# A retention layer and a ternary MLP on eight cores: four layer-norm statistics merged into two column tiles, and one direct pair fewer in the first projection

## The chip, the cores and the metric

The kernel runs on the 8 cores of one Trainium2 chip. Each core takes one of the eight sequences (2048 tokens of 1024 features) and does the whole layer for it; the cores exchange nothing. The time is that of the slowest core, in microseconds (us).

## What is computed

For each sequence x (2048 x 1024), cut to what matters:

```python
qkv = x @ Wqkv.T + b                      # 16 heads of 64; k scaled by 1/8
for t in range(L):                        # retention, as a scan over tokens
    state = g * state + outer(v_t, k_t)
    y_t = state @ q_t
x = layernorm(x + y @ out_w.T + out_b)
h = silu((x @ w1.T) * s1) * ((x @ w2.T) * s2)   # 1024 -> 4096
h = gelu((h @ h1.T) * s1h)                      # 4096 -> 4096
h = gelu((h @ h2.T) * s2h)                      # 4096 -> 4096
x = layernorm(x + (h @ w3.T) * s3)              # 4096 -> 1024
```

The layer norm is over the 1024 features, eps 1e-5, without scale and shift.

## The kernel before, in words

Activations lie transposed: features on the 128 partitions, tokens along the free axis. The tokens go in four **windows** w of 512. The unit of TensorE's work in the first part is a **dense tile**: eight matmuls of 128 x 512 that accumulate in one PSUM bank. `tile_order` writes the order of all dense tiles by hand. Each tile has a number d, a bank (`bank_of`) and a counter `ev[bank]`, which the engine that reads the bank raises. Inside the windows the banks go round three (d % 3), because the retention holds the other five: 3 and 4 for scores, 5 for the output y (`YB`), 6 for the state update (`KVB`), 7 for transposed keys. Ahead of `AFTER` lie the windows; from `AFTER` to `ENDS[0]` the tiles go round all eight banks in the order `RING`, counted back from `ENDS[0]`, so that the last tile has bank 5 and the last but one bank 4.

A window has four **steps** cl, one for each chunk c of 128 tokens. On TensorE a step is: `scores(c, 0)`, `ktrans(c)`, some dense tiles, `yout(c, 0)`, `kvout(c)`, `scores(c, 1)`, more dense tiles, `yout(c, 1)`. `FILLS[w][cl]` says how many dense tiles go where (n0 + n1 ahead of `yout(c, 0)`, n2 + n3 behind `scores(c, 1)`). `yout` and `kvout` use 64-column tiles with `tile_position=(0, p0)` (L863, L875); `scores` uses 64-row tiles (L831). VectorE does in a step: `qscale`, `mask(c, 0)`, `kscale`, its share of the dense tiles (it reads the v and op tiles, and of the u tiles every second one), `mask(c, 1)`, `state_decay`, `state_add`, and again dense tiles. ScalarE reads the q and k tiles and every first u tile (Silu), and copies y (`y_store`) and the state (`state_cast`). Each engine goes through its own list strictly in order.

Beside the retention of window w lie the tiles of the next projections (q, k, v), the output projection `op` of window w - 1, and its **layer norm** n = w - 1: ScalarE's `stat_src` makes bf16 copies and squares of the eight rows; the dense tiles `lm` and `lq` (L811) multiply them by a 128 x 128 matrix of 1/1024, which leaves the mean and the mean of squares on all partitions; VectorE copies the mean, squares it (`mean_of`, `var_of`) and subtracts; ScalarE's `rstd` makes exp(-0.5 ln(var + eps)) with a table load for Ln and Exp; VectorE's `mean_rstd` and `apply` normalise the rows (two operations a row, L1955 and L1959). In windows 1 and 2 lm and lq lie near the start of step cl = 2, in window 3 as its first tiles. The fourth norm (n = 3) has its statistics behind the windows, ahead of eight last u tiles.

The first projection of the MLP (`u`) runs twice, for two halves tb of 1024 tokens. Its 16 output pairs i come in two forms. For i < `WFROM[tb]` they are **direct**: eight dense tiles, 64 matmuls, with weights loaded by `panel`. For the others `pair(tb, i)` (L947) forms the 2 x 2 block product with **seven products** instead of eight, 56 matmuls of 512 columns, with blocks loaded by `pair_blocks`; VectorE sums weights (`weight_sums`) and combines products, ScalarE copies three products to memory (L2443) before TensorE may add to their banks. Pair i starts in banks 4 and 5 if 15 - i is even, in 0 and 1 if odd. Groups of seven products over 4096 features follow (h1, h2, w3), most of the time.

Queues: GpSimd issues the weight loads in order, each behind the semaphore of the tile that frees its place; SyncE issues x rows again for the residual and stores the normalised windows.

## Time and profile before

| | us |
|---|---|
| median of 3 runs (lowest, highest) | 2442.27 (2441.49, 2444.35) |
| the profiled execution's own time | 2442.52 |
| its span, slowest core (all cores) | 2441.0 (2437.1 to 2441.0) |
| TensorE busy | 2410.9 (99%) |
| VectorE busy | 1760.0 (72%) |
| ScalarE busy | 625.1 (26%) |
| TensorE's mean granted clock | 0.998 |

All durations below are of the profiled execution's slowest core. A matmul's own duration in the profile (379 ns) is longer than the distance to the next, as they are pipelined; distances between starts are what counts.

### The profile page before, as it was taken

To read this page: it belongs to the slowest core of one execution; us is meant where nothing else is said; L and a number is where in the kernel's file an instruction comes from. 1 tells how busy PE (TensorE), PEld (TensorE's weight loads), DVE (VectorE), ACT (ScalarE), POOL (GpSimd) and SP (SyncE) were. 2 spreads that over 40 slices of the span, in tenths; PEclk is the share of its full clock that TensorE was granted. 3 is DMA by queue.
4 is the path that set the end of the run, shared out by engine and by line. 5 is a ranking of instruction groups with operands and counts; after the bars stand their busy time and mean duration, and the time that the engine had idled before them with its cause. 6 is when DMAs were issued, how large, how long until landed. Compare 5 with 4: busy or idle time off the path is not lost.

```text
span 2441.0 us, 39496 instructions; the slowest of 8 cores (2437.1 to 2441.0 us)
## 1 busy us (share of the span) xinstructions
PE 2410.9 (99%) x13428; PEld 1248.4 (51%) x13428; DVE 1760.0 (72%) x2342; ACT 625.1 (26%) x1063; POOL 258.3 (11%) x448
## 2 busy tenths in 40 slices
PE   8999999999999999999999999999999999999998
PEld 3544444445555545555544444455555445555446
DVE  3566657777787766878766798767787657878675
ACT  4343434521111111211111344311111111211113
POOL 2000002200000100100100122100000101000010
PEclk9999999999999999999999999999999999999999
DMA  9554457845655666565576688455655666565672
GB/s 152 97 104 78 88 130 103 114 72 88 118 91 101 106 145 112 91 110 102 89 162 127 107 133 124 75 98 93 116 91 105 142 109 107 91 115 96 120 153 91
DMA packets 131877, 265.10 MB, mean 109 GB/s; under 512 B 9442, under 2 KB 80482, under 8 KB 131044
## 3 DMA queue, kind: packets, MB, share of 16 engines
q0 software_dynamic: 88768, 205.55, 53.6%
q1 hardware_dynamic: 42916, 57.02, 7.3%
q8 instruction: 116, 1.90, 0.3%
q14 instruction: 77, 0.63, 0.1%
HBM read 440.79 MB, written 27.26 MB: 192 GB/s over the span
## 4 chain that ended last, share of the span: by engine, by line
PE 95%; DMA 1%; DVE 1%; issue 1%; POOL 1%; ACT 0%; DVEq 0%; ACTq 0%; POOLq 0%
PE PS L1110 34%; PE PS L998 21%; PE PS L947 12%; PE PS L1089 6%; PE PS L1045 6%; PE PS L785 3%; PE PS L821 3%; PE PS L802 2%; PE PS L1159 2%; PE PS L793 1%; DMA PB<-wc 1%; PE PS L1223 1%; PE PS L811 1%; PE PS L909 1%; PE PS L863 0%
## 5 line engine op out<-in xcount | busy, mean ns | idle before, releaser
L1110 PE MATMUL PS<-R,PB 128*128 128x512 bf16 x2784 | 626.4, 379 | 0.0
L1110 PEld LDWEIGHTS PS<-R,PB 128*128 128x128 bf16 x2784 | 272.0, 98 | 296.3
L998 PE MATMUL PS<-R,PB 128*128 128x512 bf16 x1600 | 349.6, 379 | 0.0
L998 PEld LDWEIGHTS PS<-R,PB 128*128 128x128 bf16 x1600 | 156.3, 98 | 188.4
L2262 ACT ACTIVATE R<-TMPA,CFS 128x512 bf16<-128x512 f32 x123 | 85.9, 718 | 257.9 <-DVE TMPA L1724 129.0
L1379 DVE TENSOR_TENSOR PB<-PB 128x2048 bf16<-128x2048 bf16 x41 | 50.1, 1222 | 86.0 <-DMA PB<-h1p 40.9
L1110 PE MATMUL PS<-R 128*128 128x512 bf16 x480 | 108.5, 379 | 0.0
L705 POOL DMA_DIRECT2D PB<-h2p x96 | 51.0, 534 | 534.6 <-PE PS L1089 318.1
L1110 PE MATMUL PS<-X1T,PB 128*128 128x512 bf16 x480 | 107.5, 380 | 0.0
L705 POOL DMA_DIRECT2D PB<-h1p x92 | 48.8, 533 | 516.0 <-PE PS L1089 305.7
L696 POOL DMA_DIRECT2D PB<-w x100 | 70.2, 703 | 244.4 <-PE PS L947 192.3
L947 PE MATMUL PS<-R,PB 128*128 128x512 bf16 x400 | 94.5, 379 | 0.0
L2443 ACT COPY R<-PS 128x512 f32<-128x512 f32 x150 | 85.3, 585 | 32.8 <-PE PS L947 32.6
L998 PE MATMUL PS<-X1T,PB 128*128 128x512 bf16 x400 | 89.0, 379 | 0.0
L2262 ACT ACTIVATE R<-PS,CFS 128x512 bf16<-128x512 f32 x64 | 42.9, 688 | 179.7 <-DVE PS L1685 118.8
L2262 ACT ACTIVATE X1T<-PS,CFS 128x512 bf16<-128x512 f32 x64 | 43.0, 688 | 179.0 <-DVE PS L1685 118.9
L821 PE MATMUL PS<-X1T,PB 128*128 128x512 bf16 x384 | 84.7, 379 | 3.3 <-DVE R L1337 1.9
L785 PE MATMUL PS<-X1T,PB 128*128 128x512 bf16 x384 | 85.6, 380 | 0.0
L2450 ACT ACTIVATE R<-R,CFS 128x512 f32<-128x512 f32 x75 | 53.9, 721 | 118.7 <-DVE R L2115 118.7
L1384 DVE TENSOR_TENSOR PB<-PB 128x2048 bf16<-128x2048 bf16 x68 | 81.0, 1218 | 0.0
L2115 DVE TENSOR_TENSOR R<-PS,R 128x512 f32<-128x512 f32 x75 | 51.6, 688 | 38.9 <-PE PS L947 37.3
L1357 DVE TENSOR_TENSOR PB<-PB 128x2048 bf16<-128x2048 bf16 x52 | 63.5, 1221 | 17.3 <-PE PS L1045 9.4
(342 smaller groups left out, 3898.3 us busy)
## 6 DMA issues: line engine op xcount, KB each, us to landing
PB<-h2p POOLq DMA_DIRECT2D x96, 512.0 KB, 8.0
PB<-h1p POOLq DMA_DIRECT2D x92, 512.0 KB, 8.2
PB<-w POOLq DMA_DIRECT2D x100, 256.0 KB, 6.3
R<-h1p POOLq DMA_DIRECT2D x36, 512.0 KB, 9.2
R<-h2p POOLq DMA_DIRECT2D x32, 512.0 KB, 10.0
spd<-R SPq DMA_DIRECT2D x54, 256.0 KB, 10.9
R<-spd SPq DMA_DIRECT2D x7, 1792.0 KB, 13.3
PB<-w3p POOLq DMA_DIRECT2D x24, 512.0 KB, 12.2
```

The source lines that it names most:

```text
L696: g.dma_start(out=ublock(tb, i, role), in_=src[:, :, int(role[2]) - 1, :]).then_inc(d_u[role][i % 2], 16)
L705: g.dma_start(out=unit(unit_of(tb, i, role)), in_=block_of(kind, m, role)).then_inc(d_a[role][i % 2], 16)
L785: mm = t.matmul(bank, qkwt(ot, c), xs(w, c), start=(c == 0), stop=(c == 7))
L821: mm = t.matmul(bank, unit(4 + k % 4, wi * 1024 + c * 128, 128), x1(tb, th, c), start=(c == 0), stop=(c == 7))
L947: mm = t.matmul(bank, a[:, w, c * 128:c * 128 + 128], x, start=(c == 0 and k in (1, 7, 2)), stop=(c == 3), skip_group_check=True)
L998: mm = t.matmul(bank, unit(u, c * 128, 128), opnd(kind, tb, o, c), start=(c == 0 and k < 3), stop=(c == 15), skip_group_check=True)
L1045: mm = t.matmul(bank, s, x, start=(q == 0 and k in (1, 2, 7)), stop=(q == 7), skip_group_check=True)
L1089: mm = t.matmul(bank, s, x, start=(q == 0 and k in (1, 7)), stop=(q == 7), skip_group_check=True)
L1110: mm = t.matmul(bank, unit(u, c * 128, 128), opnd(kind, tb, o, c), start=(c == 0 and role[0] == "S"), stop=(c == 15), skip_group_check=True)
L1384: v.tensor_tensor(a, unit(unit_of(tb, g, one)), a, ALU.subtract).then_inc(v_s, 1)
L2262: s.activation(dst, src, AF.Gelu, scale=cf(name, ot, 1)).then_inc(s_g, 1)
L2443: s.copy(fbuf(tb, buf[w]), B if product == 7 else L).then_inc(s_w, 1)
```

## The change

Three edits. (1) For n = 0 to 3, `lm` and `lq` become one dense tile `ls`: the 16 matmuls stay, but each is 64 columns wide; the mean goes to partitions 0 to 63 of the bank, the mean of squares to 64 to 127, with `tile_position` (0, 0) and (0, 64) in turn. ScalarE's `mean_square` squares and copies the mean from the bank, VectorE subtracts on 64 partitions, and `rstd` fills both halves with two Exp and a copy. In the windows ls moves between `yout(c, 0)` and `kvout(c)` of step cl = 2; VectorE's `mean_rstd` and `apply` move one or two places back; the last ls is the last tile before the pairs. (2) `WFROM[0]` goes from 6 to 5: the first half has five direct pairs and eleven of seven products. (3) The four waits for the end of the retention, ahead of the tiles behind the windows, become one wait by bank at each of the first eight tiles.

```diff
-         [(2, 2, 2, 2), (2, 2, 2, 2), (3, 2, 2, 2), (2, 2, 2, 2)],
-         [(2, 2, 2, 2), (2, 2, 2, 2), (3, 2, 2, 2), (2, 2, 2, 2)],
-         [(2, 2, 2, 2), (2, 2, 2, 2), (3, 2, 2, 2), (3, 2, 2, 2)]]
+         [(2, 2, 2, 2), (2, 2, 2, 2), (2, 2, 2, 2), (2, 2, 2, 2)],
+         [(2, 2, 2, 2), (2, 2, 2, 2), (2, 2, 2, 2), (2, 2, 2, 2)],
+         [(2, 2, 2, 2), (2, 2, 2, 3), (2, 2, 2, 2), (2, 2, 2, 2)]]
-WFROM = (6, 1)
+WFROM = (5, 1)
@@ tile_order
-            tiles += q[:1] + op + q[1:] + v[:2] + stat + v[2:] + k_tiles(w + 1)
+            tiles += q[:1] + op + q[1:] + v[:4] + stat + v[4:] + k_tiles(w + 1)
-            tiles += op + u0[:8] + stat + u0[8:24]
+            tiles += op + u0[:12] + stat + u0[12:24]
-    tiles += u0[:4] + [("op", 3, oc) for oc in range(8)] + u0[4:16] + [("lm", 3), ("lq", 3)] + u0[16:]
+    tiles += u0[:4] + [("op", 3, oc) for oc in range(8)] + u0[4:16] + [("ls", 3)] + u0[16:]
@@ tensor: dense
                     for c in range(8):
-                        mm = t.matmul(bank, ONESM, ln_b(n, c) if kind == "lm" else ln_q(n, c),
-                                      start=(c == 0), stop=(c == 7))
+                        for p0, row in ((0, ln_b(n, c)), (64, ln_q(n, c))):
+                            mm = t.matmul(bank[p0:p0 + 64, :], ONESM[:, p0:p0 + 64], row, start=(c == 0), stop=(c == 7),
+                                          tile_position=(0, p0), skip_group_check=True)
@@ tensor: end of the retention
+            def retention_done(bank):
+                if bank in (3, 4):
+                    t.wait_ge(v_m, 2 * NCH)
+                elif bank == 5:
+                    t.wait_ge(s_y, 2 * NCH)
+                elif bank == 6:
+                    t.wait_ge(v_st, NCH)
+                elif bank == 7:
+                    t.wait_ge(v_kw, NCH)
...
-            t.wait_ge(v_m, 2 * NCH)
-            t.wait_ge(s_y, 2 * NCH)
-            t.wait_ge(v_st, NCH)
-            t.wait_ge(v_kw, NCH)
             for d in range(AFTER, ENDS[0]):
+                if d < AFTER + 8:
+                    retention_done(BANK[d])
                 dense(d)
@@ tensor: a step
-                    for d in range(d, d + n0 + n1):
+                    stat = w > 0 and cl == 2
+                    for d in range(d, d + n0 + n1 - stat):
                         dense(d)
                     yout(c, 0)
+                    if stat:
+                        d += 1
+                        dense(d)
                     kvout(c)
@@ vector: dense_out
+                elif kind == "ls":
+                    n = tl[1]
+                    v.wait_ge(p_dn, d + 1)
+                    v.wait_ge(s_st, 2 * n + 2)
+                    var = var_of(n)[0:64, :]
+                    v.tensor_sub(var, bank[64:128, :], var).then_inc(done, 1)
@@ vector: a step
-                    if ln and cl == 2:
-                        mean_rstd(w - 1)
+                    if ln and cl == 3:
+                        apply(w - 1, 4, 6)
                     mask(c, 1)
+                    if stat:
+                        d += 1
+                        dense_out(d)
                     state_decay(c)
                     state_add(c)
-                    if ln and cl == 2:
-                        apply(w - 1, 0, 2)
                     if ln and cl == 3:
                         apply(w - 1, 6, 8)
                     for d in range(d + 1, d + 1 + n2):
                         dense_out(d)
                     if ln and cl == 2:
-                        apply(w - 1, 2, 4)
+                        mean_rstd(w - 1)
+                        apply(w - 1, 0, 2)
                     for d in range(d + 1, d + 1 + n3):
                         dense_out(d)
                     if ln and cl == 2:
-                        apply(w - 1, 4, 6)
+                        apply(w - 1, 2, 4)
@@ scalar
+            def mean_square(n):
+                d = AT[("ls", n)]
+                bank = PS[BANK[d]][:]
+                s.wait_ge(p_dn, d + 1)
+                if n > 0:
+                    s.wait_ge(v_nrm, 8 * n)
+                s.activation(var_of(n)[0:64, :], bank[0:64, :], AF.Square).then_inc(s_st, 1)
+                s.copy(mean_of(n)[0:64, :], bank[0:64, :]).then_inc(s_st, 1)
             def rstd(n):
+                if n < 4:
+                    s.wait_ge(*evac(AT[("ls", n)]))
+                    var = var_of(n)[0:64, :]
+                    s.activation(var, var, AF.Ln, bias=cf("eps")[0:64, :]).then_inc(s_ln, 1)
+                    s.copy(mean_of(n)[64:128, :], mean_of(n)[0:64, :])
+                    s.wait_ge(s_ln, n + 1)
+                    s.activation(rstd_of(n)[0:64, :], var, AF.Exp, scale=-0.5)
+                    s.activation(rstd_of(n)[64:128, :], var, AF.Exp, scale=-0.5).then_inc(s_rs, 1)
+                    return
@@ scalar: a step
-                    if ln and cl == 2:
-                        rstd(w - 1)
                     for d in range(d + 1, d + 1 + n1):
                         dense_out(d)
...
                     y_store(c, 0)
+                    if ln and cl == 2:
+                        mean_square(w - 1)
+                        rstd(w - 1)
                     for d in range(d + 1, d + 1 + n2):
                         dense_out(d)
```

Behind the windows ScalarE does `mean_square(3)` and `rstd(3)` where `rstd(3)` was. VectorE's `u_stage` counts its rows of `apply` from the last statistics tile; as no u tile follows it any more, all eight rows of n = 3 go into `pair_out`, one to a pair.

## Rows read from the trace of the kernel before

**Rows 1.** The page: the span, and the busy time of each engine.

```profile
span 2441.0 us, 39496 instructions; the slowest of 8 cores (2437.1 to 2441.0 us)
PE 2410.9 (99%) x13428; PEld 1248.4 (51%) x13428; DVE 1760.0 (72%) x2342; ACT 625.1 (26%) x1063; POOL 258.3 (11%) x448
```

**Rows 2.** TensorE's waits: who was waited for, us in total, times, longest.

```profile
PE PS L821 <- DVE R L1337: 1.9, 2, 1.1
PE PS L793 <- DVE R L1309: 1.4, 2, 0.7
PE PS L821 <- ACT R L2423: 1.4, 1, 1.4
PE PS L947 <- ACT R L2443: 1.1, 1, 1.1
...
PE PS L811 <- ACT R L2217: 0.3, 1, 0.3
```

**Rows 3.** Busy time by stretch: one seven-product pair of the first half.

```profile
435.84:447.93 12.09, 12.09 (x58) 5.46 (x57) 9.10 (x15) 6.07 (x10) 2.81 (x4) 1.00 0.65 89
```

**Rows 4.** Timeline, TensorE, window 1: start, us, engine, line, operation, count, [idle before].

```profile
156.40 0.39 PE L857 MATMUL PS<-R 128*128 128x128 bf16 x4
156.72 0.41 PE L863 MATMUL PS<-R 128*64 128x128 bf16 x8
156.97 0.42 PE L875 MATMUL PS<-R 128*64 128x64 bf16 x16
...
157.65 5.35 PE L793 MATMUL PS<-R,X1T 128*128 128x512 bf16 x24
163.71 1.89 PE L793 MATMUL PS<-R,X1T 128*128 128x512 bf16 x8 [0.71 <-DVE R L1309]
```

**Rows 5.** Timeline, VectorE, window 1: two rows of apply, then v tiles.

```profile
160.47 1.29 DVE L1955 TENSOR_TENSOR R<-R,VRS 128x512 f32<-128x512 f32 x2
...
162.87 1.28 DVE L1309 TENSOR_TENSOR R<-PS,TMPA 128x512 bf16<-128x512 f32 x2
```

**Rows 6.** Timeline, TensorE and VectorE, window 3.

```profile
297.89 5.35 PE L821 MATMUL PS<-X1T,PB 128*128 128x512 bf16 x24
303.96 1.89 PE L821 MATMUL PS<-X1T,PB 128*128 128x512 bf16 x8 [0.72 <-DVE R L1337]
...
298.07 0.69 DVE L1976 TENSOR_TENSOR R<-PS,R 128x512 bf16<-128x512 f32 x1 [0.32 <-PE PS L831]
```

**Rows 7.** Timeline behind the last statistics: TensorE, VectorE, ScalarE.

```profile
372.26 13.98 PE L821 MATMUL PS<-X1T,PB 128*128 128x512 bf16 x64
...
372.60 0.69 DVE L1330 TENSOR_TENSOR VRS<-PS,VRS 128x512 f32<-128x512 f32 x1 [0.24 <-PE PS L811]
...
373.37 1.28 ACT L2221 ACT_TABLE_LOAD   x1 [5.29 <-DVE VRS L1330]
374.66 0.72 ACT L2221 ACTIVATE VRS<-VRS,CFS 128x512 f32<-128x512 f32 x1
375.47 0.63 ACT L2223 ACTIVATE VRS<-VRS 128x512 f32<-128x512 f32 x1
376.12 1.28 ACT L2209 ACT_TABLE_LOAD   x1
```

**Rows 8.** Timeline, ScalarE and TensorE, in the second pair.

```profile
402.21 2.52 ACT L2443 COPY R<-PS 128x512 f32<-128x512 f32 x5
...
403.03 1.89 PE L947 MATMUL PS<-PB,R 128*128 128x512 bf16 x8 [1.08 <-ACT R L2443]
```

**Rows 9.** DMA issues at 325 and at 369 us: count, size, us to landing.

```profile
PB<-w POOLq DMA_DIRECT2D x1, 512.0 KB, 16.9
...
PB<-w POOLq DMA_DIRECT2D x4, 256.0 KB, 8.0
```

**Rows 10.** Weight loads by form: count, busy us, mean ns.

```profile
L857 PEld LDWEIGHTS PS<-R 128*128 128x128 bf16 x64 | 4.9, 98 | 3.8
L863 PEld LDWEIGHTS PS<-R 128*64 128x64 bf16 x256 | 8.1, 109 | 3.3
```

More of the change, by code:

```diff
@@ L154, in tile_order @@
         op = [("op", w - 1, oc) for oc in range(8)]
-        stat = [("lm", w - 1), ("lq", w - 1)]
+        stat = [("ls", w - 1)]
         if w == 0:
@@ L276, in build @@
         v_tt, v_sw, v_w, v_g, s_w, s_si = sem("v_tt"), sem("v_sw"), sem("v_w"), sem("v_g"), sem("s_w"), sem("s_si")
+        s_st = sem("s_st")
         v_s, v_c, v_t, v_r, v_ac, v_q = (
@@ L510, in wt_count @@
         def wt_count(k):
-            return k // 4 + 1 if k < 32 else WFROM[0] // 2 + (k - 32) // 4 + 1
+            return k // 4 + 1 if k < 32 else (2 * WFROM[0] + 3 - k % 4) // 4 + (k - 32) // 4 + 1
         def staged(g):
@@ L802, in dense @@
                         mm = t.matmul(bank, w2(c, oc * 128, 128), yw(w, c), start=(c == 0), stop=(c == 7))
-                elif kind in ("lm", "lq") and tl[1] >= 4:
+                elif kind in ("lm", "lq"):
                     n = tl[1]
@@ L806, in dense @@
                     mm = t.matmul(bank, ONESF, (ACC if kind == "lm" else ACCQ)[n % 2], start=True, stop=True)
-                elif kind in ("lm", "lq"):
+                elif kind == "ls":
                     n = tl[1]
@@ L1317, in dense_out @@
                                            ).then_inc(done, 1)
+                elif kind == "ls":
+                    n = tl[1]
[3 more added lines that the diff above has]
+                    v.tensor_sub(var, bank[64:128, :], var).then_inc(done, 1)
                 elif kind == "lm":
@@ L1320, in dense_out @@
                     v.wait_ge(p_dn, d + 1)
-                    if 0 < n < 4:
-                        v.wait_ge(v_nrm, 8 * n)
                     v.tensor_copy(mean_of(n), bank).then_inc(done, 1)
@@ L1328, in dense_out @@
                     v.wait_ge(p_dn, d + 1)
-                    v.wait_ge(v_sq, n + 1)
+                    v.wait_ge(v_sq, n - 3)
                     v.tensor_sub(var_of(n), bank, var_of(n)).then_inc(done, 1)
@@ L2036, in _ @@
                     kscale(c)
-                    for d in range(d, d + n0 + n1):
+                    stat = w > 0 and cl == 2
+                    for d in range(d, d + n0 + n1 - stat):
                         dense_out(d)
-                    if ln and cl == 2:
-                        mean_rstd(w - 1)
+                    if ln and cl == 3:
+                        apply(w - 1, 4, 6)
                     mask(c, 1)
+                    if stat:
+                        d += 1
+                        dense_out(d)
                     state_decay(c)
                     state_add(c)
-                    if ln and cl == 2:
-                        apply(w - 1, 0, 2)
                     if ln and cl == 3:
@@ L2154, in u_stage @@
             def u_stage(tb, first, last, todo):
-                stat = AT[("lq", 3 if tb == 0 else 5)]
+                stat = AT[("ls", 3) if tb == 0 else ("lq", 5)]
                 for d in range(first, last):
@@ L2516, in _ @@
                     todo = 0
-                elif tl[0] == "lq":
+                elif tl[0] == "ls":
+                    mean_square(3)
                     rstd(3)
```

## The prediction

> **What bounds the kernel now.** I read the page first, then the waits of TensorE, then its timeline, then the timelines of the two engines that release it. The page: TensorE is busy 2410.9 of 2441.0 us [rows 1]. Its waits: between 140 and 410 us there are five that matter here, 6.1 us together [rows 2]; the others of the list lie at the program's start (first loads) and in its last products, and the change touches neither. The steady state: one seven-product pair (56 matmuls of 512 columns) lasts 12.09 us at a granted clock of 1.00, the 2.4 GHz level, so a matmul takes 12.09 / 56 = 0.216 us and a tile of eight 1.73 us; VectorE is busy 9.10 us of it [rows 3]. So a matmul slot that goes is time that goes, as long as the stage in which it goes has no new wait.
>
> **The sum, part by part.** I write E for the moment at which the eight slots of a merged statistics tile end.
>
> *Merged statistics.* Four times, lm and lq (16 matmuls, 3.45 us) become ls: again 16 matmuls of 512 columns, but 64 output columns wide and in two column tiles. Where such pairs stand in the trace (L863), eight matmuls of 128 columns begin at 156.72 and the next group at 156.97: 0.25 us [rows 4]. A quarter of 0.216, 0.054 us, is what one such matmul streams, so in sequence they would take 0.43. The two tiles do run side by side. Nothing shows it for 512 columns; the bounds are no gain (16 slots, 3.45 us) and half (8 slots, 1.73 us). I take half, as a pair at 128 columns takes 0.25 / 4 = 0.06 us, about the streaming of one of them, and longer streams give the loads more cover, not less. Gain 1.73 x 4 = 6.91 us; bounds 0 and 6.91. The four full-width ones ahead (L857) begin at 156.40, 0.32 us before L863, and stream 4 x 0.054 = 0.22: a change of tiling costs 0.10 us [rows 4]; in the windows ls lies between yout and kvout, both in the same tiling, so none is added; the last ls, between u tiles and a pair, adds two, 0.2 us. The Trainium skill says that a change of tiling mode drains the engine (TensorEngine Tiling (Array Packing), Tiling Modes); the 0.10 us agrees.
>
> *One direct pair fewer.* i = 5 of the first half goes from eight direct tiles (64 matmuls) to a seven-product pair (56): 8 x 0.216 = 1.73 us gained.
>
> *Windows 1 and 2: the second half of step cl = 2.* Before, VectorE does the rstd product, mask, decay, add and four operations of apply ahead of the v tiles; v5 is read at 162.87 instead of on its arrival [rows 5], and TensorE, which has three banks, resumes at 163.71 after 24 matmuls from 157.65: 6.06 - 5.18 = 0.88 us lost; the same again in window 2 (the second of the two waits) [rows 2, 4]. After, by the same durations: ls ends at 155.3, kvout and scores at 156.0, mask to 157.5, the subtraction to 158.2 (ScalarE's square and copy, 1.2 us, are done by 156.9, so VectorE doesn't wait for them), decay and add to 159.6, v4 and v5 by 160.8. v7 is free to start at 161.3 on v4's bank. The applies now follow, 2.4 us for two rows [rows 5], and v6, v7 are read by 165.2; the k tile that needs v6's bank comes at 166.0. The rest of apply moves into cl = 3: mask and kscale end at about 171.2, and kvout wants them at 171.6, the tightest place (0.4 us spare; if it fails the price is the deficit, some tenths, twice). Gain 0.88 x 2 = 1.76 us; bounds 0 and 1.76.
>
> *Window 3.* The tiles are u tiles, whose first half goes through ScalarE with Silu. Removed: two waits for VectorE's L1337, 1.9 us idle together [rows 2], with 0.17 each for the modelled end of the last matmul (at the first, 303.96 - 297.89 - 24 x 0.216 = 0.89 where the row says 0.72 [rows 6]), and 0.46 (idle 0.3 [rows 2] and the same allowance) at lm for the squares, since ls comes later behind them: 2.7 us. Added: ls needs ScalarE's square and copy; VectorE's subtraction stands behind mask(c, 1), which starts at E + 0.9 (kvout and scores 0.7, then 0.18 [rows 6]) and lasts 1.2, so it starts at E + 2.1. Then, from the subtraction's start: the table load 0.77 later, Ln 1.29 behind that, 0.6 for Ln, 0.6 each for the added copy and one Exp, 0.65 to the load back, which lasts 1.3 [rows 7]. The Silu of u12 starts at E + 2.1 + 0.77 + 1.29 + 3 x 0.6 + 0.65 + 1.3 = E + 7.9. What waits on TensorE for an operation of ScalarE starts 0.8 after that operation's start [rows 8]: E + 8.7. Before, the rstd stood behind u8's Silu with more tiles between; now u12, 13, 14 give cover only to E + 0.7 + 3 x 1.73 = E + 5.9, as u15 takes u12's bank. New stall 2.8 us (0 if ScalarE's loads cost less than shown, 4 if the state cast gets in between). VectorE catches up in it. Net of waits: 2.8 - 2.7 = 0.1 us more.
>
> *End of the windows.* The four waits ahead of all tiles become one by bank. But 25 tiles follow, so the first has bank 5, and bank 5 waits for the last y_store, which is what TensorE waited for before, 1.4 us [rows 2]. Costed at nothing gained; at most 0.5.
>
> *The last ls and the first pair.* Before, eight u tiles stood behind the statistics, and the first pair (i = 6) used banks 0 and 1. Now ls is the last tile, in bank 5, and the first pair, i = 5, starts in banks 4 and 5. What reads a bank starts 0.34 us behind the slots that fill it (372.26 to 372.60 [rows 7]). ScalarE: square from E + 0.35, copy to E + 1.5; VectorE's subtraction E + 1.6 to 2.3; the second product starts at E + 2.5 instead of 0.96: stall 1.55. Then rstd(3) stands ahead of the pair's copies on ScalarE: load E + 2.4, Ln 3.7, copy 4.3, two Exp to 6.0, first copy 6.05 to 6.63, third product pair at E + 6.9 [rows 7, 8], which without that would be at 5.1: 1.8. Together 3.3 us lost; bounds 1.5 (rstd hidden) and 5. The pair's blocks are loaded once panel 7 is read, nine tiles or 15.5 us ahead of it; four such loads landed in 8.0 us at the median [rows 9], so they are there. Gone is the stall in the second pair, where ScalarE's copies came late, idle 1.08 [rows 8], with 0.17 as above 1.25 us; its cause, VectorE held by six rows of apply and by blocks that landed late, is gone, since the blocks of pair 6 are asked for 2 us earlier against its start and one row of apply goes with each pair. Those eight rows cost 1.4 us each beside 9.10 busy of 12.09 [rows 3]: hidden. SyncE's store of window 3 waits for the eighth row, which now comes in the eighth pair; SyncE's next work is in the h1 groups, three pairs (36 us) later: hidden too.
>
> *Sum:* 6.91 + 1.73 (matmuls) + 1.76 (windows 1, 2) - 0.1 (window 3) - 0.2 - 3.3 + 1.25 (end of the u tiles) = 8.05, say 8.0 us. The profiled execution took 2442.5 us, the span and 1.5 us around it; the median of the runs is 2442.3, so 0.2 less. 2442.3 - 8.0 = 2434.3 us.
>
> **The rivals.**
> (1) *The new stalls hardly come.* If ScalarE's chain is shorter than I make it or the banks come free otherwise, up to 2.8 + 3.3 us return: 2428 to 2431. For: all of it is a sum of single latencies. Against: the table loads are in the rows, and both waits are on named banks.
> (2) *More waits than I found.* kvout at the start of cl = 3, the u tile behind the 2.8 us stall, blocks of pair 5 late by some us (one panel beside a store took 16.9 us [rows 9]): 3 to 7 us more, 2437.5 to 2441. For: VectorE has 0.4 us spare at one place in each of three windows. Against: a wait that delays TensorE gives VectorE the time back.
> (3) *The change doesn't do what it says:* at 512 columns the two tiles take turns, so ls costs 3.45 us again. The sum is 8.0 - 6.9 = 1.1: 2441.2. Against it is the row of L863.
> (4) *Slower:* the tiles take turns and the weight loads show too. A load for a 64-column tile takes 0.109 us, a full one of twice the columns 0.098 [rows 10]; if each of the 64 stood uncovered, 64 x 0.109 = 7.0 us are added to (3): 2442.3 - 1.1 + 7.0 = 2448. It decides against the change from 1.1 / 64 = 17 ns uncovered per load. Against it: at 128 columns two loads of 0.109 us go with each pair of 0.06 us, so they are covered even there. The Trainium skill names the danger: column tiling excludes the fast weight load (TensorEngine Tiling (Array Packing), Gotcha 2: Feature Incompatibilities); the longer load of half as many columns agrees with that, the pace of L863 says that it costs nothing.
>
> **How the numbers follow.** Forecast, 2431 to 2437.4: 0.58. (1), 2428 to 2431: 0.14. (2): 0.15. (3): 0.06. (4): 0.04. Something on the slow side outside these, 0.03. What a measurement of this kernel tells from no change is about 0.2%, 4.9 us, so under 2437.4 counts as faster: 0.58 + 0.14 = 0.72; same 0.15 + 0.06 = 0.21; slower 0.07. The range leaves out the lower half of (1) and all from (3) on: 2429.5 to 2440.5.
>
> **What would show it.** (a) ls: 16 matmuls and 1.7 us to the next group; 3.5 says (3). (b) No wait of L793 for L1309 in windows 1 and 2. (c) In window 3 one wait for ScalarE's Silu of about 2.8 us three u tiles behind ls, none for L1337. (d) The 1.4 us wait for the last y_store still there. (e) At the first pair two waits, about 1.5 for the subtraction and 1.8 for ScalarE's copy, and none in the second. (f) From there to the end the same distances as before. The forecast is wrong if (a) fails, or if (b) to (e) sum to something else by over 3 us.

## The result, and the profile after

The median of eight runs of the changed kernel is 2435.48 us, the kernel before took 2443.05 in the same comparison, 7.6 us more. In some executions of either kernel the cores of one die ran at a lower clock (2715 to 2809 us here), and ratios are of the others alone. The ratio is 0.9971, with a 95% interval of 0.9961 to 0.9981: 0.29% or 7.1 us less, between 4.6 and 9.5; 8.0 us had been forecast, and 2434.3 us. These runs show a gain and can't tell 7 us from 8; what is said below of single microseconds rests on the profiles.

The page of the changed kernel, as in [rows 1] (the profiled execution itself took 2434.9 us, 1.5 more than its span):

```profile
span 2433.4 us, 39547 instructions; the slowest of 8 cores (2429.0 to 2433.4 us)
PE 2403.4 (99%) x13420; PEld 1246.2 (51%) x13420; DVE 1761.8 (72%) x2344; ACT 636.6 (26%) x1085; POOL 260.1 (11%) x450
```

Eight matmuls fewer in number, 7.5 us less of busy TensorE. Its idle time is the same as before in sum (2433.4 - 2403.4 = 30.0 us, before 30.1), but other waits make it up. TensorE's waits after, on the slowest core (3): who was waited for, us in total, times, longest; the list as in [rows 2], with line numbers shifted by the new code (L821 is now L823, L947 is L949, L1337 is L1356, L2423 is L2464, L2443 is L2484, L1330 is L1338).

```profile
PE PS L823 <- ACT TMPA L2231: 3.0, 1, 3.0
PE PS L949 <- ACT R L2484: 2.8, 2, 1.9
...
PE PS L949 <- DVE VRS L1338: 1.3, 1, 1.3
PE PS L823 <- ACT R L2464: 1.0, 1, 1.0
```

All waits for VectorE in windows 1 to 3 are gone (L1309 twice and L1337 twice in [rows 2]). Three new ones stand there: 3.0 us for a Silu in window 3, and 1.3 and 1.9 for the last statistics at the first pair. The eight cores agree on these three to 0.1 us; only core 3 has the second wait in the row of L2484.

The statistics themselves, window 1, TensorE's timeline (columns as in [rows 4]):

```profile
152.52 0.39 PE L859 MATMUL PS<-R 128*128 128x128 bf16 x4
152.84 0.41 PE L865 MATMUL PS<-R 128*64 128x128 bf16 x8
153.09 0.38 PE L813 MATMUL PS<-X1T,CBS 128*64 128x512 bf16 x1
153.09 0.38 PE L813 MATMUL PS<-R,CBS 128*64 128x512 bf16 x1
...
154.81 0.42 PE L877 MATMUL PS<-R 128*64 128x64 bf16 x16
155.16 0.40 PE L833 MATMUL PS<-R 64*128 64x128 bf16 x8
155.49 7.08 PE L794 MATMUL PS<-R,X1T 128*128 128x512 bf16 x32
```

A matmul of the mean (from X1T) and one of the mean of squares (from R) start in the same moment or within 0.01 us, eight times over; 16 matmuls last from 153.09 to 154.81, 1.72 us. And the 32 matmuls of four v tiles behind them run without a gap, where before one stood behind 24 [rows 4].

Window 3 on the same core, the first place where TensorE pays for it:

```profile
291.05 0.42 PE L877 MATMUL PS<-R 128*64 128x64 bf16 x16
291.39 0.40 PE L833 MATMUL PS<-R 64*128 64x128 bf16 x8
291.72 5.35 PE L823 MATMUL PS<-X1T,PB 128*128 128x512 bf16 x24
300.07 1.89 PE L823 MATMUL PS<-X1T,PB 128*128 128x512 bf16 x8 [3.00 <-ACT TMPA L2231]
...
303.25 7.07 PE L823 MATMUL PS<-X1T,PB 128*128 128x512 bf16 x32
```

The eight slots of ls end (E) at 291.05. What holds the fourth u tile is this chain on VectorE and ScalarE, timelines of the same core (first column the start; in brackets the idle time before):

```profile
293.22 0.69 DVE L1338 TENSOR_TENSOR VRS<-PS,VRS 64x512 f32<-64x512 f32 x1
```

```profile
291.37 0.59 ACT L2248 ACTIVATE VRS<-PS 64x512 f32<-64x512 f32 x1 [1.20 <-PE PS L813]
291.86 0.57 ACT L2249 COPY MB<-PS 64x512 f32<-64x512 f32 x1
...
293.99 1.28 ACT L2255 ACT_TABLE_LOAD   x1 [1.57 <-DVE VRS L1338]
295.29 0.72 ACT L2255 ACTIVATE VRS<-VRS,CFS 64x512 f32<-64x512 f32 x1
296.04 0.62 ACT L2256 COPY MB<-MB 64x512 f32<-64x512 f32 x1
296.66 0.63 ACT L2258 ACTIVATE VRS<-VRS 64x512 f32<-64x512 f32 x1
297.30 0.63 ACT L2259 ACTIVATE VRS<-VRS 64x512 f32<-64x512 f32 x1
297.95 1.28 ACT L2231 ACT_TABLE_LOAD   x1
299.25 0.69 ACT L2231 ACTIVATE TMPA<-PS,CFS 128x512 f32<-128x512 f32 x1
```

The subtraction starts at E + 2.2, the Silu at E + 8.2, TensorE at E + 9.0. With 0.17 us for the modelled end of the last matmul this wait costs 3.2 us. The second place is the first pair (TensorE, same core):

```profile
363.47 1.04 PE L949 MATMUL PS<-X1T,PB 128*128 128x512 bf16 x4
365.80 1.02 PE L949 MATMUL PS<-X1T,PB 128*128 128x512 bf16 x4 [1.29 <-DVE VRS L1338]
366.66 1.89 PE L949 MATMUL PS<-R,PB 128*128 128x512 bf16 x8
370.42 1.89 PE L949 MATMUL PS<-PB,R 128*128 128x512 bf16 x8 [1.87 <-ACT R L2484]
```

**Two costs that the forecast did not have.** The first is on core 3 alone, in the last pair of the first half. TensorE and VectorE there:

```profile
492.39 1.89 PE L949 MATMUL PS<-PB,R 128*128 128x512 bf16 x8 [0.94 <-ACT R L2484]
```

```profile
487.58 0.69 DVE L2113 TENSOR_TENSOR R<-PB 128x1024 bf16<-128x1024 bf16 x1 [2.10 <-DMA PB<-w]
```

VectorE's weight sum waited 2.1 us for its blocks, and TensorE lost 0.9 behind it. SyncE's store of window 3 (1 MB), issued at 403 to 407 us before, is now issued at 455 to 459, as it waits for the last of the eight rows of `apply`. Block loads follow it. Their landing time, in the issues of 464 to 478 us on core 3, before and then after (count, KB each, median us):

```profile
PB<-w POOLq DMA_DIRECT2D x5, 256.0 KB, 6.2
```

```profile
PB<-w POOLq DMA_DIRECT2D x5, 256.0 KB, 16.0
```

Core 3 is the far end of this: over the eight cores the medians of such issues are 5.9 to 8.4 us before and 9.5 to 16.0 after, and only at 16.0 did TensorE wait.

The second is on five other cores (0, 2, 4, 5 and 7): behind the 3.0 us wait of window 3 TensorE comes back at its lower level. Busy time by stretch, 295 to 310 us (columns as in [rows 3]: PE, PEld, DVE, ACT, POOL, then the granted clock), first core 0, then core 3:

```profile
295.00:310.00 15.00, 11.95 (x70) 5.46 (x69) 11.01 (x17) 7.25 (x11) 0.53 (x1) 0.89 0.39 70
...
295.00:310.00 15.00, 12.00 (x78) 5.79 (x77) 10.27 (x17) 8.60 (x13) 0.53 (x1) 1.00 0.42 71
```

On core 0 the timeline has

```profile
298.68 3.41 PE L823 MATMUL PS<-X1T,PB 128*128 128x512 bf16 x8 [3.00 <-ACT TMPA L2231]
...
303.59 6.85 PE L823 MATMUL PS<-X1T,PB 128*128 128x512 bf16 x31
```

so from the restart to the next u tiles pass 4.91 us, on core 3 (300.07 to 303.25) 3.18. One of the 32 matmuls has no record on core 0, which makes its distance 0.22 too long: 1.5 us are lost to a granted clock that fell from 2.4 to 1.2 GHz. Counted from the restart to the end of the windows, without the wait there, the five cores take 20.50 to 20.65 us and the other three 18.97, so the fall costs 1.5 to 1.7 us, 1.6 in the mean. On core 0 the clock falls 0.3 us ahead of the restart, on the other four 0.2 to 0.6 us behind it. In the kernel before no core's clock falls in this window; its waits there are 1.1 us and less. The Trainium skill describes it (TensorE: Matmul & The Clock Gate, HAM oscillation): a gap in which TensorE idles can send it back to the half clock, and the work behind the gap starts slowly. Core 0 agrees; cores 1, 3 and 6, with the same wait, do not show it.

**The account.** From the scores of step cl = 2 in window 1 to the group behind the first half's pairs, slowest core against slowest core, it is 361.46 us before (core 0) and 354.46 after (core 3): 7.0 less. Core 3's wait in the last pair is 0.94 + 0.17 for the modelled end of a matmul, so without it the difference is 8.1, the sum of the prediction being 8.05. But these are two different cores, and the prediction took the stall in the second pair (1.25 us) from core 0: the kernel before has it on cores 0, 2, 4, 5 and 6 and not on 1, 3 and 7. Each core against itself gives this (us less than before):

| core | measured | 8.05, less what that core shows |
|---|---|---|
| 6 | 8.0 | 8.05 |
| 1 | 6.7 | 8.05 - 1.25 (no stall before) = 6.8 |
| 0, 2, 4, 5 | 6.0 to 6.4 | 8.05 - 1.6 (clock) = 6.4 |
| 3 | 5.6 | 8.05 - 1.25 - 1.1 (blocks) = 5.7 |
| 7 | 5.3 | 8.05 - 1.25 - 1.6 = 5.2 |

So the sum holds to 0.4 us on every core, and the mean is 6.3 less. From there to the end the two slowest cores take 1932.6 and 1932.4 us, the mean of the eight 0.8 less after than before. Of that, 0.6 us is one wait in the last products, 0.9 us before and 0.3 after; its cause is open, as no run looks for it. Over the eight cores the mean distance from the same scores to the end is 2293.5 before and 2286.4 after, 7.1 less.

### The profile page after: what moved, and what is told of

The parts are those of the page before. It is cut to its first block, busy times and chain, and to the rows that moved or that the text cites. A ratio compares the mean times of both kernels' runs of the same rounds, so it can differ in the third digit from the quotient of the medians.

```text
span 2433.4 us, 39547 instructions; the slowest of 8 cores (2429.0 to 2433.4 us)
## 1 busy us (share of the span) xinstructions
PE 2403.4 (99%) x13420; PEld 1246.2 (51%) x13420; DVE 1761.8 (72%) x2344; ACT 636.6 (26%) x1085; POOL 260.1 (11%) x450
## 4 chain that ended last, share of the span: by engine, by line
PE 96%; DMA 2%; ACT 1%; issue 1%; POOL 0%; DVE 0%; DVEq 0%; ACTq 0%; POOLq 0%
PE PS L1112 34%; PE PS L1000 21%; PE PS L949 12%; PE PS L1047 6%; PE PS L1091 6%; PE PS L786 3%; PE PS L823 3%; PE PS L803 2%; PE PS L1161 2%; PE PS L794 2%; DMA PB<-wc 1%; PE PS L1225 1%; PE PS L911 1%; DMA PB<-w 1%; PE PS L865 0%
## 5 line engine op out<-in xcount | busy, mean ns | idle before, releaser
L1112 PE MATMUL PS<-X1T,PB 128*128 128x512 bf16 x480 | 107.5, 379 | 0.0
L949 PE MATMUL PS<-R,PB 128*128 128x512 bf16 x416 | 98.3, 379 | 0.0
L2484 ACT COPY R<-PS 128x512 f32<-128x512 f32 x156 | 88.3, 585 | 30.0 <-PE PS L949 29.6
L1000 PE MATMUL PS<-X1T,PB 128*128 128x512 bf16 x400 | 88.9, 379 | 0.0
L786 PE MATMUL PS<-X1T,PB 128*128 128x512 bf16 x384 | 85.6, 379 | 0.0
L823 PE MATMUL PS<-X1T,PB 128*128 128x512 bf16 x320 | 70.6, 379 | 4.0 <-ACT TMPA L2231 3.0
## 6 DMA issues: line engine op xcount, KB each, us to landing
R<-h1p POOLq DMA_DIRECT2D x36, 512.0 KB, 10.4
```

What stands on the lines that cost most here:

```text
L786: mm = t.matmul(bank, qkwt(ot, c), xs(w, c), start=(c == 0), stop=(c == 7))
L823: mm = t.matmul(bank, unit(4 + k % 4, wi * 1024 + c * 128, 128), x1(tb, th, c), start=(c == 0), stop=(c == 7))
L949: mm = t.matmul(bank, a[:, w, c * 128:c * 128 + 128], x, start=(c == 0 and k in (1, 7, 2)), stop=(c == 3), skip_group_check=True)
L1000: mm = t.matmul(bank, unit(u, c * 128, 128), opnd(kind, tb, o, c), start=(c == 0 and k < 3), stop=(c == 15), skip_group_check=True)
L1112: mm = t.matmul(bank, unit(u, c * 128, 128), opnd(kind, tb, o, c), start=(c == 0 and role[0] == "S"), stop=(c == 15), skip_group_check=True)
L2484: s.copy(fbuf(tb, buf[w]), B if product == 7 else L).then_inc(s_w, 1)
```

## The experiments

All are edits of the changed kernel. Medians stand against its 2435.48 us, ratios against the kernel before; e4, e6, e8, e9 and e12 rest on one run each, without an interval. I also compare the mean span of the eight cores in the profiled execution, 2431.7 us for the changed kernel; in six of its runs it lies between 2431.5 and 2432.3, so a difference of some tenths shows nothing by itself.

**e1_in_turn: the tiles in turn.** Is it the order (left, right, left, right) that makes the pairs overlap?

```diff
-                    for c in range(8):
-                        for p0, row in ((0, ln_b(n, c)), (64, ln_q(n, c))):
+                    for p0, row_of in ((0, ln_b), (64, ln_q)):
+                        for c in range(8):
```

> The changed kernel, but the sixteen matmuls of each merged statistics tile run first all eight of the left column tile, then all eight of the right. If the gain of the merge is that two column tiles stream side by side, each of the four tiles takes 16 slots again, 3.45 us instead of 1.72, and the kernel takes 4 x 1.73 = 6.9 us more than the changed one (2435.5), about 2442.4, beside 2443.0 for the kernel before. If the gain came from the moved work of VectorE or from the narrower matmuls as such, the tile stays at 1.7 us and the time at 2435.5.

Measured: 2439.01, ratio 0.9988 (0.9978 to 0.9998), 3.5 us more than the changed kernel. That is half of the 6.9 expected of tiles that take turns. The timeline of core 2 says why:

```profile
151.52 1.24 PE L813 MATMUL PS<-X1T,CBS 128*64 128x512 bf16 x5
152.39 0.40 PE L813 MATMUL PS<-R,CBS 128*64 128x512 bf16 x1
...
153.92 0.38 PE L813 MATMUL PS<-R,CBS 128*64 128x512 bf16 x1
153.93 0.62 PE L877 MATMUL PS<-R 128*64 128x64 bf16 x13
154.49 0.40 PE L833 MATMUL PS<-R 64*128 64x128 bf16 x8
```

The right tile's first matmul, ninth in the program, starts 0.87 us behind the left tile's first, while the left tile has half of its own to go. From the first matmul of ls to the scores it takes 2.97 us here and 2.07 after, 0.90 more; four times that is 3.6. So here queued matmuls of a free tile go ahead of those of a busy one, and my size for "in turn" was wrong. The Trainium skill says that matmuls start strictly in program order (TensorE: Matmul & The Clock Gate, Part 3); these rows differ, for two column tiles, and the measurement decides.

**e11_one_tile: all in one tile.** Both rows of sums go to the left tile, so the statistics are not the reference's (VectorE adds the left half where it subtracted the right); 16 matmuls of 64 columns remain.

```diff
-                    for c in range(8):
-                        for p0, row in ((0, ln_b(n, c)), (64, ln_q(n, c))):
-                            mm = t.matmul(bank[p0:p0 + 64, :], ONESM[:, p0:p0 + 64], row, start=(c == 0), stop=(c == 7),
-                                          tile_position=(0, p0), skip_group_check=True)
+                    for row_of in (ln_b, ln_q):
+                        for c in range(8):
+                            mm = t.matmul(bank[0:64, :], ONESM[:, 0:64], row_of(n, c), start=(c == 0), stop=(c == 7),
+                                          tile_position=(0, 0), skip_group_check=True)
...
-                    v.tensor_sub(var, bank[64:128, :], var).then_inc(done, 1)
+                    v.tensor_tensor(var, bank[0:64, :], var, ALU.add).then_inc(done, 1)
```

> The changed kernel with all sixteen matmuls of each merged statistics tile in the left column tile, eight for the mean and then eight for the mean of squares into the same 64 partitions, so that no two can stream side by side; VectorE adds on the left half in place of subtracting the halves, so the layer norms' statistics are not those of the reference. The number, width and length of the matmuls are those of the changed kernel. My theory: the run with the two halves in turn took 2.6 instead of 3.45 us a tile only because the queue lets the right tile start beside the left; here a tile takes 3.45 us, and the kernel 4 x 1.73 = 6.9 us more than the changed one: 2442.4, no gain over the kernel before. Rival: matmuls into 64 columns are shorter as such, or the gain is VectorE's order: under 2440.

Measured: ratio 1.0006 (0.9994 to 1.0017), nothing left of the gain. Core 7:

```profile
152.93 1.89 PE L813 MATMUL PS<-X1T,CBS 128*64 128x512 bf16 x8
154.66 1.46 PE L813 MATMUL PS<-R,CBS 128*64 128x512 bf16 x6
155.74 0.22 PE L877 MATMUL PS<-R 128*64 128x64 bf16 x1
155.95 0.38 PE L813 MATMUL PS<-R,CBS 128*64 128x512 bf16 x1
...
156.17 0.62 PE L877 MATMUL PS<-R 128*64 128x64 bf16 x14
156.73 0.40 PE L833 MATMUL PS<-R 64*128 64x128 bf16 x8
```

From the first matmul of ls to the scores it takes 3.80 us, 1.73 more than with two tiles; four times that is 6.9, the term of the sum, measured by its absence. The fastest run, 2441.09, is 6.5 above the changed kernel's fastest, 2434.58. With no parallel tiles the whole change would be worth nothing. It also bears on rival (4): in one tile, too, a matmul takes (154.66 - 152.93) / 8 = 0.216 us, so the loads of 64 columns are covered.

**e9_old_apply: VectorE's order in windows 1 and 2.** `mean_rstd` and two rows of `apply` go back ahead of the v tiles.

```diff
                     state_add(c)
+                    if ln and cl == 2 and w < 3:
+                        mean_rstd(w - 1)
+                        apply(w - 1, 0, 2)
...
-                    if ln and cl == 2:
+                    if ln and cl == 2 and w == 3:
                         mean_rstd(w - 1)
                         apply(w - 1, 0, 2)
```

> The changed kernel, but in windows 1 and 2 VectorE does the rstd product and the first two rows of apply ahead of v4 and v5 again, as the kernel before did. My theory: the idle time for v tiles (0.7 us in each of the two windows of the kernel before, none in the changed one) was VectorE's order; it is back, and longer, since VectorE now waits there for ScalarE's second Exp: 0.7 to 2 us in each of windows 1 and 2, 1.8 to 4 us in all. Rival: it went because the statistics take fewer slots and fewer operations of VectorE, and doesn't come back.

Measured: 2446.57 in one run, 11 us more than the changed kernel and more than the kernel before; the mean span is 9.8 more than the changed kernel's. Waits of TensorE, core 1, then VectorE there:

```profile
PE PS L794 <- DVE R L1324: 7.0, 2, 3.5
```

```profile
159.09 0.69 DVE L1969 TENSOR_TENSOR MB<-MB,VRS 128x512 f32<-128x512 f32 x1 [1.45 <-ACT VRS L2262]
```

The expectation was far too small. The merged tile comes later and has ScalarE's square, copy, Ln and Exps behind it; with the old order VectorE waits for them (1.45 us) while three banks of v tiles stand unread. The clock follows: behind the wait of 3.5 us it is 0.91 in 150 to 170 us on that core, and it falls on seven cores in window 1 and on six in window 2. So the moved `apply` is no extra of the change but its condition: 1.76 us of the gain against before, 10 to 11 against the same kernel without it.

**e3_silu_first: ScalarE's order in window 3.** ScalarE reads the u tile before it starts `rstd`.

```diff
                     if ln and cl == 2:
                         mean_square(w - 1)
+                    if ln and cl == 2 and w < 3:
                         rstd(w - 1)
                     for d in range(d + 1, d + 1 + n2):
                         dense_out(d)
+                    if cl == 2 and w == 3:
+                        rstd(w - 1)
```

> The changed kernel, but in window 3 ScalarE reads u12 (Silu) ahead of the Ln and Exp of the layer norm instead of behind them. My theory: the wait of 3.0 us for that Silu goes, VectorE comes some 0.5 us late once at the start of step cl = 3, so 2.6 us less than the changed kernel: 2432.9. Rival: ScalarE's chain only moves on, and the same 3 us are waited for at the next Silu (u14) or by VectorE: 2435.5.

Measured: ratio 0.9958 (0.9938 to 0.9978), an interval that overlaps the changed kernel's; mean span 2428.7, 3.1 less than the changed kernel. The wait for the Silu is gone on all cores, and the granted clock in its stretch is 1.00 on all eight. A new wait of 0.9 to 1.0 us has come on all of them, here core 5:

```profile
PE PS L877 <- DVE R L2004: 1.0, 1, 1.0
```

kvout at the start of cl = 3 waits for kscale: without the stall VectorE has no time to catch up. By the waits, 3.17 go and 1.1 come in the mean, 2.1 us; with 1.6 of clock on five of eight cores (1.0 in the mean) 3.1. So the clock explains what the waits do not.

**e12_shorter_wait: the wait 0.6 us shorter.** In window 3 ScalarE's copy of the mean's upper half goes behind that Silu.

```diff
+            def mean_half(n):
+                return s.copy(mean_of(n)[64:128, :], mean_of(n)[0:64, :])
...
-                    s.copy(mean_of(n)[64:128, :], mean_of(n)[0:64, :])
+                    if n != 2:
+                        mean_half(n)
...
-                    s.activation(rstd_of(n)[64:128, :], var, AF.Exp, scale=-0.5).then_inc(s_rs, 1)
+                    op = s.activation(rstd_of(n)[64:128, :], var, AF.Exp, scale=-0.5)
+                    if n != 2:
+                        op.then_inc(s_rs, 1)
...
+                    if cl == 2 and w == 3:
+                        mean_half(w - 1).then_inc(s_rs, 1)
```

> The changed kernel, but in window 3 ScalarE's copy of the mean to the upper half comes behind the Silu of u12 instead of ahead of it. The wait of 3.0 us for that Silu should be 2.4 us on every core. In the changed kernel TensorE ran at the lower clock level for some us behind that wait on five of eight cores, which cost 1.7 us each. If the drop hangs on how long the engine idled, it should be on fewer cores here, none perhaps; if it hangs on the place (the load of the chip at that time), on as many.

Measured: 2434.25 in one run, mean span 2430.9, 0.9 lower. The wait is 2.4 us on every core, and four of eight (0, 2, 4, 6) still have 0.89 in the stretch. Core 2:

```profile
297.58 3.36 PE L823 MATMUL PS<-X1T,PB 128*128 128x512 bf16 x8 [2.43 <-ACT TMPA L2231]
```

The 0.6 us taken from ScalarE's chain are 0.6 us of the wait, as the sum had it. Whether the shorter idle time makes the fall rarer is not shown: behind the unchanged wait of 3.0 us the clock falls on 5 cores in the changed kernel, e1, e2 and e5, on 7 in e6 and e8, and on 3 in e4 and e9, so 4 of 8 is within that spread. What is shown is that 2.4 us can be enough, and that behind the 1.9 us at the first pair, on all cores of every run that has it, the clock stays up.

**e5_ls_earlier: cover for the last statistics.** ls goes two u tiles ahead of the pairs, and `rstd(3)` behind the next u tile on ScalarE.

```diff
-    tiles += u0[:4] + [("op", 3, oc) for oc in range(8)] + u0[4:16] + [("ls", 3)] + u0[16:]
+    tiles += u0[:4] + [("op", 3, oc) for oc in range(8)] + u0[4:14] + [("ls", 3)] + u0[14:]
@@ scalar
                     mean_square(3)
+                elif d == AT[("ls", 3)] + 1:
                     rstd(3)
```

> The changed kernel, but the last merged statistics tile lies ahead of the last two u tiles, and ScalarE does its Ln and Exp behind the Silu of the first of them. My theory: the two waits at the first pair (idle 1.3 for the subtraction, 1.9 for ScalarE's copy) were the price of the last tile being the statistics tile; they shrink to 0.4 each at most: 2.5 us less than the changed kernel, about 2433. Rival: the waits belong to the first pair whatever stands ahead of it (its weight sums, its blocks), and stay over 2 us together: 2435.5.

Measured: 2433.14, ratio 0.9962 (0.9947 to 0.9977). At the first pair 0.3 us is left of 1.3 + 1.9; on cores 0, 2 and 7 a wait of 0.9 to 1.3 us for ScalarE's copies is back in the second pair. By the waits, 3.0 less on five cores and some 1.7 on three are due, 2.5 in the mean. The clock takes 0.25 more in the mean than in the changed kernel: it falls on five cores again, but on two of them the lower level lasts twice as long and costs 2.7 us. The mean span is 2.3 lower, as these two make it. So these two waits are real time, and the short distance between ls and the pairs is their cause.

**e2_six_direct: six direct pairs again.** `WFROM = (6, 1)`.

> The changed kernel with six direct pairs, as before, so that eight u tiles stand behind the last statistics again and the first pair uses banks 0 and 1. My theory: eight matmuls more (+1.7 us), the two waits at the first pair (idle 1.3 and 1.9, 3.5 us with 0.17 each) gone, the wait in the second pair (1.1 to 1.25) back: about -0.6, so 2434.9, no difference that can be measured. Rival: the fewer matmuls are worth their slots, and the waits at the first pair would only move into the pairs: 2437.2.

Measured: 2435.42, ratio 0.9973 (0.9962 to 0.9983), the same time. The slots of 1.73 us come back, and with them a wait for VectorE, on all eight cores; the two at the first pair are gone:

```profile
PE PS L949 <- DVE R L2137: 1.6, 1, 1.6
```

1.73 + 1.77 more against 1.46 + 2.04 less is 0.0. The edit "five direct pairs" is worth 1.73 us of matmuls, and in this kernel it is paid back at once: within the intervals, all the gain is there without it.

**e4_four_waits and e6_bank_swap: the end of the windows.** e4 puts the four waits back ahead of all tiles; e6 exchanges the banks of the first two tiles, so that bank 5 comes second.

```diff
@@ e4
+            for bank in (3, 5, 6, 7):
+                retention_done(bank)
             for d in range(AFTER, ENDS[0]):
-                if d < AFTER + 8:
-                    retention_done(BANK[d])
@@ e6
+    BANK[AFTER], BANK[AFTER + 1] = BANK[AFTER + 1], BANK[AFTER]
```

> The changed kernel with the four waits for the end of the retention ahead of the tiles behind the windows again. My theory: the first tile waits for the last y_store either way, as it has bank 5; the idle time there is 1.0 to 1.2 us with the waits by bank and 1.2 to 1.4 with the four, so 0.2 us at most. Rival: the waits by bank gave back 1 us or more, and this run waits over 2 us there.

> The changed kernel with the banks of the first two tiles behind the windows exchanged, so that the first has bank 6 and the second bank 5. My theory: the waits by bank brought nothing only because the first tile has the bank of the last y_store; now the idle time of 1.0 to 1.2 us there is gone (0 to 0.2), 1.2 us less. Rival: the first u tile waits for something else too (its panel, the bank's reader), and the idle time stays over 0.8 us.

Measured: e4 2435.47, its wait for y_store 1.25 to 1.41 us on the cores, against 1.04 to 1.19 with waits by bank: the edit is worth 0.2 us by the waits, too little for the spans to show, as bank 5 comes first. e6 2434.99: the wait is gone on all eight cores (its line is in no list), 1.0 to 1.2 us, but the mean span is only 0.3 lower. The clock has most of the rest: behind the 3.0 us wait of window 3 it falls on seven cores in this run, on two of them for twice as long, which takes 1.6 us in the mean instead of 1.0.

**e8_two_rows: SyncE's store earlier.** Two rows of `apply` to a pair from the second pair on.

```diff
-                    n = tb + 1 if i >= WFROM[tb] + tb else 0
+                    n = 2 if i >= WFROM[tb] + 1 else 0 if tb else 1
```

> The changed kernel, but from the second pair on two rows of apply go with each pair, as in the second half of the tokens, so that the eighth row comes in the fifth pair and the 1 MB store of window 3 four pairs earlier. My theory: the wait of 0.9 us in the last pair, seen on one core of the changed kernel, came from that store beside the last pair blocks (14.4 us to landing there); here the blocks of the last two pairs land in under 12 us and no core waits for ScalarE's copies in the last pair. VectorE has 9.1 + 2.8 of 12.1 us busy in a pair and doesn't hold TensorE up. Rival: VectorE falls behind, and TensorE waits in pairs 2 to 5 for 1 us or more; or the store only collides with earlier blocks and the same 1 us is waited there. Time as the changed kernel within 1 us.

Measured: 2435.33. The store is issued at 422 us instead of 458, the same five block loads land in 7.5 to 10.4 us over the eight cores instead of 9.5 to 16.0, and no core waits in the last pair. So the late store lengthens the landing. That it is the cause of core 3's 0.9 us is likely and not shown: e1, e3, e4, e5 and e6 keep the late store, their loads land in 8.0 to 14.0 us, and none of their cores waits there either. The wait is seen once, at the longest landing of all. The mean span of e8 is 2432.6, not below the changed kernel's; the clock falls on seven cores here instead of five, 0.3 us of it, and the rest is open.

**e7_all_three and e10_all_five: the stalls together.** e7 is e3, e5 and e6. e10 adds e8 and moves VectorE's `apply(2, 4)` of window 3 behind the kscale that made kvout wait.

```diff
@@ e10, vector: a step
                     if ln and cl == 3:
-                        apply(w - 1, 4, 6)
+                        apply(w - 1, 4 if w < 3 else 2, 6)
...
-                    if ln and cl == 2:
+                    if ln and cl == 2 and w < 3:
                         apply(w - 1, 2, 4)
```

> Three edits of the runs before together: ScalarE reads u12 ahead of its Ln and Exp in window 3, the last statistics tile lies ahead of the last two u tiles, and the first tile behind the windows has bank 6. My theory: the waits are of separate places and add up: 3.2 us (wait) and up to 1.7 (the clock that fell behind it on most cores) less 1.1 for kvout, 3.1 at the first pair less up to 1.5 in the second, 1.2 at the end of the windows: 6 to 7.5 us less than the changed kernel, 2428 to 2429.5. Rival: what is saved ahead is waited for in the pairs, whose blocks then come late: 2431 or more, and idle time of over 2 us in the first two pairs.

> The three edits, with two rows of apply to a pair from the second pair on, and in window 3 the rows 2 and 3 of apply behind kscale instead of ahead of qscale. My theory: the wait of kvout for kscale (0.9 to 1.0 us), which the first edit brought, goes, and no core waits in the last pairs beside the store of window 3: 1 to 1.5 us less than with three edits, 2427 to 2428.5. Rival: VectorE has no room in window 3 or in the pairs, and a u tile waits for it instead: same as with three, or 1 us more.

Measured: e7 2428.79, ratio 0.9946 (0.9929 to 0.9963), mean span 6.8 below the changed kernel. The three apart give 3.1 + 2.3 + 0.3 = 5.7. In e5 and e6 the clock took more than in the changed kernel, and in e7 it falls on no core; without that they give 3.1 + 2.5 + 1.0 = 6.6. e10: 2427.92, ratio 0.9943 (0.9927 to 0.9958). The ratios don't tell the two apart. The mean span of five runs each does, 2425.0 and 2424.3: the 0.9 us for kvout go, and 0.4 to 0.5 (the last y_store) come. Of e10, core 6:

```profile
PE PS L824 <- ACT R L2465: 0.4, 1, 0.4
PE PS L950 <- DVE R L1357: 0.3, 1, 0.3
```

This version beats both kernels: 7.6 us under the changed one, so that its gain over the kernel before is twice that of the change.

## Why the prediction came out, step by step

- **The merged statistics (6.91 us): right**, 1.72 us for 16 matmuls (after), and 6.9 us by e11 without the parallel tiles. Taking the end "half" of the bounds, for the row of L863, was the choice that carried the forecast. That the order of issue decides how much of it comes (half of it in e1) was no part of the reasoning.
- **One direct pair fewer (1.73): right as a term**, and e2 shows it is eaten by the waits at the first pair, which the sum also had (3.3). The prediction set the gain of 1.25 in the second pair apart from that; together the edit comes to nothing.
- **The second pair (1.25 gained): right for the core it was read on.** Three of the eight cores (1, 3, 7) had no such stall before, and the core that became the slowest, 3, is one of them: against itself it gained 5.6 us.
- **Windows 1 and 2 (1.76): right**, no wait for a v tile is left there. The kvout at the start of cl = 3, "0.4 us spare", holds in all three windows; e3 shows by its 1.0 us that the spare of window 3 hangs on the stall ahead of it. e9 shows how much hangs on the order: with the old one the waits are 7 us.
- **Window 3 (a new stall of 2.8): right in mechanism and nearly in size**, 3.0 + 0.17. Ln, copy and two Exps together take 2.66 us from start to start, not 2.45. **Missed:** that a stall of this length costs more than itself. On five cores 1.6 us go to the lower clock, a term that the sum did not have; no wait of the kernel before in this part is long enough to show it.
- **End of the windows (nothing, at most 0.5): right**, 1.04 to 1.19 us over the cores instead of 1.25 to 1.41, the 0.2 that e4 gives back.
- **First pair (3.3 lost): right**, 1.29 and 1.87 with 0.17 each are 3.5. The second pair's stall is gone as said.
- **"SyncE's next work is three pairs later: hidden too": wrong for the loads.** The step asked what waits behind the store on its own queue, and not what lies beside it on the DMA engines: the pair blocks on GpSimd's. They land in 9.5 to 16.0 us instead of 5.9 to 8.4. On core 3, the slowest in that execution, it came to 0.9 us; on the other seven it was hidden.
- **From the first half's pairs to the end ("the same distances as before"): nearly.** The mean is 0.8 us less, 0.6 of it in one wait of the last products, which the sum left out and no run explains.
- **Sum:** in the part that the change touches, 8.05 were forecast and 6.3 came in the mean of the cores: 1.0 less by the clock, 0.5 by the stall that three cores never had, 0.1 by the blocks. The unforeseen 0.8 at the end brings it to 7.1. That the slowest cores also differ by 7.0, or 8.1 without the blocks, is in part chance: it sets a core that had the stall before against one that kept its clock after.
- **The rivals:** (3) and (4) fell with the rows above and with e11. (1) fell: both stalls came. (2) named the u tile, kvout and the blocks of pair 5; none of these came. Blocks did land late, those of the last pair, for about 1 us on one core.

## What to carry to other kernels

Matmuls that use 64 of 128 columns ran here as two column tiles in half the time, at 512 columns too, and the order that alternates tiles gave all of it; but a shared bank brings a later reader, so the chain behind it (subtract, table load, Ln, Exp, load back) has to be laid where neither the next tile's bank nor the next reader stands behind it. Where a change trades matmul slots for one long wait, count the wait's length and then look at the granted clock behind it on every core: waits of 1.9 us and less cost what they show, one of 2.4 to 3.5 us cost some 1.6 more on three to seven of eight cores here, and it differs from run to run on which. A stall that one core shows is to be looked for on all eight before its end is counted as a gain. And a transfer moved later is to be held against every queue's loads of its new stretch, not only its own queue's.

## What the runs showed of the hardware

- **Clock after a single gap.** The granted clock fell behind a wait of 2.4 us on 4 of 8 cores (e12), behind one of 3.0 us on 3 to 7 of 8 (the changed kernel and seven edits of it), behind two of 3.5 us on 7 and 6 of 8 (e9), and behind none of 1.9 us or less. A fall cost 1.5 to 1.7 us on the changed kernel's cores, and 2.7 to 2.8 on two cores each of e5 and e6.
- **Column tiles run ahead of program order.** In e1 the right tile's matmuls start amid the left tile's; in e11, where ls uses the left tile alone, a matmul of kvout (L877) that stands behind it in the program starts before its last one. Within the tile that is busy the rows shown keep the order of the program.
- **Loads beside a 1 MB store.** Loads of 256 KB, issued at 464 to 478 us, landed in 5.9 to 8.4 us (medians of eight cores) with the store at 403 to 407 us, in 7.5 to 10.4 with it at 420 to 422 (e8), and in 9.5 to 16.0 with it at 455 to 459.
